# A graph network's node pass: exponential two steps ahead of the normalising, powers for two steps at once

## What was changed

ScalarE's body k now runs relu and exponential of step k+1, the normalising of step k-2 and the evacuation of step k-3 (before: normalising k-1, exponential k+1, evacuation k-1). VectorE writes rows `rr` in four slots and takes `ve`, the power and the shift once for two steps; the shift of steps k-2 and k-1 stands behind the ELU of an even step k. `to_rows` of step k-4 stands in body k (before: k-2), and GpSimd's scatter follows at step s-5 (before: s-3). In the other passes only the widths of `expo` and `lneps` and counts of shared semaphores are adapted.

```diff
 # n_scalar
+                act.wait_ge(r["nm"], k.turn(2) + 1)
                 out_wait(act, k)
                 wait(act, r["tr"], k.s - NB + 1)
                 for j in range(J):
-                    act.activation(y[:, k.slot(NB), j, :], rr[:, b, j, :], ACT.Identity, bias=nm[:, b, j:j + 1], scale=rsd[:, b, j:j + 1]).then_inc(r["y"], 1)
+                    c = k.slot(2) * J + j
+                    act.activation(y[:, k.slot(NB), j, :], rr[:, k.slot(NB), j, :], ACT.Identity, bias=nm[:, k.slot(NB) // 2, c:c + 1],
+                                   scale=rsd[:, k.slot(NB) // 2, c:c + 1]).then_inc(r["y"], 1)
...
                 def body(k):
-                    if not (k.known() and k.s == 0):
-                        normed(k.plus(-1))
                     if live(k.plus(1), NS):
                         relu_exp(k.plus(1))
-                    if not (k.known() and k.s == 0):
-                        evac(k.plus(-1))
+                    if not (k.known() and k.s < 2):
+                        normed(k.plus(-2))
+                    if not (k.known() and k.s < 3):
+                        evac(k.plus(-3))
...
 # n_gpsimd
-                    wait(pool, r["y"], J * (k.s - 1))
-                    pool.wait_ge(r["ve"], k.s + 1)
-                    pool.tensor_tensor(out=rsd[:, b, :], in0=ve, in1=expo[:, :], op=ALU.pow).then_inc(r["rs"], 1)
+                    wait(pool, r["y"], J * (2 * p - 2))
+                    wait(pool, r["nm"], p - 1)
+                    pool.wait_ge(r["ve"], p + 1)
+                    pool.tensor_tensor(out=rsd[:, p % 2, :], in0=ve, in1=expo[:, :], op=ALU.pow).then_inc(r["rs"], 1)
...
                 for s in range(NS):
-                    rstd(beat(s, NB))
-                    if s > 2:
-                        to_edges(beat(s - 3, NB))
+                    if s % 2 == 1:
+                        rstd(s // 2)
+                    if s > 4:
+                        to_edges(beat(s - 5, NB))
...
 # n_vector, body
+                    if b == 0 and not (k.known() and k.s == 0):
+                        shift(k.plus(-2))
                     v.wait_ge(r["elu"], 2 * (k.s + 1))
                     v.wait_ge(n_x[k.slot(NB)], 16 * (k.turn(NB) + USES[k.slot(NB)] + 1))
-                    wait(v, r["y"], J * (k.s - 1))
-                    v.tensor_tensor(out=rr[:, b, :, :], in0=xt[:, k.slot(NB), :, :], in1=unit, op=ALU.add).then_inc(r["r"], 1)
-                    if not (k.known() and k.s == 0):
-                        shift(k.plus(-1))
+                    wait(v, r["y"], J * (k.s - NB + 1))
+                    v.tensor_tensor(out=rr[:, k.slot(NB), :, :], in0=xt[:, k.slot(NB), :, :], in1=unit, op=ALU.add).then_inc(r["r"], 1)
...
-                    v.wait_ge(r["mv"], J * (k.s + 1))
-                    v.tensor_tensor(out=ve, in0=mv[:, b, :, 1], in1=lneps[:, :], op=ALU.add).then_inc(r["ve"], 1)
-                    if not (k.known() and k.s < 2):
-                        to_rows(k.plus(-2))
+                    if b == 1:
+                        v.wait_ge(r["mv"], J * (k.s + 1))
+                        wait(v, r["rs"], k.turn(2))
+                        v.tensor_tensor(out=ve, in0=mv[:, k.slot(NB) // 2, :, 1], in1=lneps[:, :], op=ALU.add).then_inc(r["ve"], 1)
+                    if not (k.known() and k.s < 4):
+                        to_rows(k.plus(-4))
```

More of the change, by code:

```diff
@@ L174, in gnn_program @@
         onepe = sb("onepe", [P, 1])
-        expo = sb("expo", [P, J])
-        lneps = sb("lneps", [P, J])
+        expo = sb("expo", [P, 2 * J])
+        lneps = sb("lneps", [P, 2 * J])
         bnA = sb("bnA", [P, FH])
@@ L724, in rstd @@
                 pool.wait_ge(self.s["mv"], J * (k.s + 1))
-                pool.tensor_tensor(out=self.ve, in0=self.mv[:, :, 1], in1=lneps[:, :], op=ALU.add).then_inc(self.s["ve"], 1)
+                pool.tensor_tensor(out=self.ve, in0=self.mv[:, :, 1], in1=lneps[:, 0:J], op=ALU.add).then_inc(self.s["ve"], 1)
                 wait(pool, self.s["y"], J * k.s)
                 pool.wait_ge(self.s["ve"], k.s + 1)
-                pool.tensor_tensor(out=self.rs, in0=self.ve, in1=expo[:, :], op=ALU.pow).then_inc(self.s["rs"], 1)
+                pool.tensor_tensor(out=self.rs, in0=self.ve, in1=expo[:, 0:J], op=ALU.pow).then_inc(self.s["rs"], 1)
             def scale(self, v, k, r, y):
@@ L1369, in node_pass @@
             ex = take([2, J, D])
-            rr = take([2, J, D])
+            rr = take([NB, J, D])
             y = take([NB, J, D])
             st = take([J, 6])
[L1373 to L1376, removed]
+            mv = take([2, 2 * J, 2])
+            ve = take([2 * J])
+            rsd = take([2, 2 * J])
+            nm = take([2, 2 * J])
             gap = take([1])
@@ L1381, in node_pass @@
             r = dict(nodes, **nodes2)
+            assert NS % 2 == 0 and NB == 4
             def out_wait(eng, k):
@@ L1439, in normed @@
                 def normed(k):
-                    b = k.slot(2)
-                    act.wait_ge(r["nm"], k.s + 1)
+                    act.wait_ge(r["nm"], k.turn(2) + 1)
                     out_wait(act, k)
@@ L1454, in body, with rstd @@
                 def body(k):
-                    if not (k.known() and k.s == 0):
-                        normed(k.plus(-1))
                     if live(k.plus(1), NS):
                         relu_exp(k.plus(1))
-                    if not (k.known() and k.s == 0):
-                        evac(k.plus(-1))
-                run_beats(act, NS, body, NB)
-                normed(beat(NS - 1, NB))
+                    if not (k.known() and k.s < 2):
+                        normed(k.plus(-2))
+                    if not (k.known() and k.s < 3):
+                        evac(k.plus(-3))
+                run_beats(act, NS, body, NB, peel=2 * NB)
+                for s in range(NS - 2, NS):
+                    normed(beat(s, NB))
+                    evac(beat(s - 1, NB))
                 evac(beat(NS - 1, NB))
             def n_gpsimd(pool):
-                def rstd(k):
-                    b = k.slot(2)
-                    wait(pool, r["y"], J * (k.s - 1))
-                    pool.wait_ge(r["ve"], k.s + 1)
-                    pool.tensor_tensor(out=rsd[:, b, :], in0=ve, in1=expo[:, :], op=ALU.pow).then_inc(r["rs"], 1)
+                def rstd(p):
+                    wait(pool, r["y"], J * (2 * p - 2))
+                    wait(pool, r["nm"], p - 1)
+                    pool.wait_ge(r["ve"], p + 1)
+                    pool.tensor_tensor(out=rsd[:, p % 2, :], in0=ve, in1=expo[:, :], op=ALU.pow).then_inc(r["rs"], 1)
                 def to_edges(k):
@@ L1478, in n_gpsimd @@
                 for s in range(NS):
-                    rstd(beat(s, NB))
-                    if s > 2:
-                        to_edges(beat(s - 3, NB))
-                for s in range(NS - 3, NS):
+                    if s % 2 == 1:
+                        rstd(s // 2)
+                    if s > 4:
+                        to_edges(beat(s - 5, NB))
+                for s in range(NS - 5, NS):
                     to_edges(beat(s, NB))
@@ L1496, in shift @@
                 def shift(k):
-                    b = k.slot(2)
-                    v.wait_ge(r["rs"], k.s + 1)
+                    b = k.slot(NB) // 2
+                    v.wait_ge(r["rs"], k.turn(2) + 1)
+                    wait(v, r["y"], J * (k.s - 2))
                     v.scalar_tensor_tensor(out=nm[:, b, :], in0=mv[:, b, :, 0], scalar=-1.0, in1=rsd[:, b, :], op0=ALU.mult, op1=ALU.mult).then_inc(r["nm"], 1)
@@ L1516, in body @@
                     for j in range(J):
-                        v.bn_stats(st[:, j, :], rr[:, b, j, :]).then_inc(r["st"], 1)
+                        v.bn_stats(st[:, j, :], rr[:, k.slot(NB), j, :]).then_inc(r["st"], 1)
+                    if b == 0:
+                        wait(v, r["nm"], k.turn(2) - 1)
                     v.wait_ge(r["st"], J * (k.s + 1))
@@ L1520, in body @@
                     for j in range(J):
-                        v.bn_aggr(mv[:, b, j, :], st[:, j, :]).then_inc(r["mv"], 1)
-                    v.wait_ge(r["mv"], J * (k.s + 1))
-                    v.tensor_tensor(out=ve, in0=mv[:, b, :, 1], in1=lneps[:, :], op=ALU.add).then_inc(r["ve"], 1)
-                    if not (k.known() and k.s < 2):
-                        to_rows(k.plus(-2))
[L1526 to L1529, removed]
+                        v.bn_aggr(mv[:, k.slot(NB) // 2, b * J + j, :], st[:, j, :]).then_inc(r["mv"], 1)
+                    if b == 1:
[4 more added lines that the diff above has]
+                        to_rows(k.plus(-4))
+                run_beats(v, NS, body, NB, peel=NB + 1)
+                shift(beat(NS - 2, NB))
+                for s in range(NS - 4, NS):
+                    to_rows(beat(s, NB))
             return n_sync, n_scalar, n_gpsimd, n_vector, n_tensor
@@ L1558, in last_pass @@
             r = dict(nodes, **nodes3)
-            Z = NS
+            Z, ZP = NS, NS // 2
```

(12 more changed lines are left out.)

## What the kernel has to compute

```python
# layer 2: out = segment_sum(ft[src] * alpha, dst)   (50000 x 256)
x = _layernorm(x + elu(out))          # mean, variance, (x - m) / sqrt(v + eps) per row
# layer 3 begins:
h = x @ W.T                           # (50000 x 256)
a_s = einsum('nhc,hc->nh', h, att_src)
a_d = einsum('nhc,hc->nh', h, att_dst)
```

## The kernel as it stood

| what | value |
|---|---|
| time, median of 3 | 6044.81 us |
| profiled execution, its time / span | 6047.81 / 6045.9 us |
| L1435 (once a step), first to last start | 4044.7 to 4737.8 us, 98 times: 7.145 us a step |
| 4300 to 4600 us, busy: PE / DVE / ACT / POOL | 216.81 / 239.99 / 211.99 / 214.82 us |
| 4300 to 4600 us: granted clock, DMA share, rate | 0.95, 0.94, 300 GB/s |

### Profiler output for the unedited kernel

One profiled execution on the slowest core, in us unless ns is written; L12 is line 12 of the kernel. 1 busy time (PEld: TensorE's weight loads), 2 busy tenths in 40 slices (PEclk: granted clock), 3 DMA queues, 4 the chain that ended last, 5 costly groups with the idle time before them and its releaser, 6 DMA issues. The chain is left out here.

```text
span 6045.9 us, 71391 instructions
## 1 busy us (share of the span) xinstructions
PE 4319.5 (71%) x16758; PEld 2850.1 (47%) x16758; DVE 3787.9 (63%) x10195; ACT 1979.5 (33%) x3345; POOL 3625.6 (60%) x3361
## 2 busy tenths in 40 slices
PE   1466649989999999999999777757777300036665
PEld 1344425546666666666666566655555200012222
DVE  2344435556666666666666466668878554568888
ACT  0111115532222222222222122227777300026666
POOL 2378854445555555555555566647777666657777
PEclk6778869999999999999999878779999755568888
DMA  9977779963333333333333233339999422259998
GB/s 358 382 168 146 135 165 365 366 234 122 115 115 116 121 119 120 115 115 119 118 122 102 91 121 120 120 130 298 301 297 300 156 86 85 83 179 320 317 325 279
DMA packets 497944, 1125.27 MB, mean 186 GB/s; under 512 B 165814, under 2 KB 248714, under 8 KB 497814
## 3 DMA queue, kind: packets, MB, share of 16 engines
q1 hardware_dynamic: 346380, 913.22, 44.1%
q0 software_dynamic: 113184, 174.84, 12.1%
q10 hardware_dynamic: 38250, 35.85, 2.0%
HBM read 623.20 MB, written 543.83 MB: 193 GB/s over the span
## 5 line engine op out<-in xcount | busy, mean ns | idle before, releaser
L946 PE MATMUL psum<-arena,W1b 128*128 128x512 f32 x1568 | 725.3, 605 | 0.0
L969 PE MATMUL psum<-W2b,arena 128*128 128x256 f32 x3136 | 725.2, 379 | 0.0
L734 DVE TENSOR_SCALAR arena<-arena 128x256 f32<-128x256 f32 x784 | 462.6, 651 | 302.0 <-POOL arena L729 302.0
L540 PE MATMUL psum<-arena 128*128 128x324 f32 x980 | 360.1, 535 | 362.6 <-DVE arena L460 265.1
L969 PEld LDWEIGHTS psum<-W2b,arena 128*128 128x128 f32 x3136 | 573.1, 190 | 66.3 <-issue 0.5
L1623 PE MATMUL psum<-arena,ident 128*128 128x512 f32 x784 | 428.3, 700 | 242.5 <-POOL arena L1672 238.5
L859 ACT ACTIVATE arena<-psum,hbias 128x512 f32<-128x512 f32 x392 | 269.3, 687 | 860.2 <-PE psum L946 860.2
L1426 PE MATMUL psum<-Wg,arena 128*128 128x264 f32 x1568 | 407.6, 417 | 170.5 <-ACT arena L1451 158.9
L1088 POOL DMA_INDIRECT tab<-arena,IDX x392 | 405.4, 1034 | 194.6 <-issue 117.8
L946 PEld LDWEIGHTS psum<-arena,W1b 128*128 128x128 f32 x1568 | 281.7, 189 | 429.9 <-issue 429.9
L823 POOL DMA_INDIRECT xd_d<-arena,FE x392 | 412.0, 1051 | 106.2 <-issue 105.8
(11 more groups left out here) (225 smaller groups left out, 9267.9 us busy)
## 6 DMA issues: line engine op xcount, KB each, us to landing
arena<-tab SPq DMA_DIRECT2D x194, 544.0 KB
arena<-in_x SPq DMA_DIRECT2D x194, 512.0 KB
x_d<-arena SPq DMA_DIRECT2D x194, 512.0 KB
arena<-x_d SPq DMA_DIRECT2D x194, 512.0 KB
tab<-zero SPq DMA_DIRECT2D x132, 486.0 KB
tab<-blank SPq DMA_DIRECT2D x97, 544.0 KB
h_d<-arena SPq DMA_DIRECT2D x97, 528.0 KB
arena<-h_d SPq DMA_DIRECT2D x97, 528.0 KB
```

Of the source, the lines that this page charges most:

```text
L540: last = pe.matmul(psum[:, 2 + j, 0:TW0], same[:, k.slot(2), i, j * P:(j + 1) * P], msg[:, k.slot(NX), i, :], start=(i == j), stop=(i == J ...
L734: v.tensor_scalar(y[:, j, :], r[:, j, :], self.mv[:, j, 0:1], self.rs[:, j:j + 1], ALU.subtract, ALU.mult).then_inc(self.s["y"], 1)
L946: last = pe.matmul(psum[:, BR + c % RING, :], W1b[:, f, c * P:(c + 1) * P], x1T[:, f, :], start=False, stop=(f == FH - 1))
L969: last = pe.matmul(outB(j), hid[:, c, j * P:(j + 1) * P], W2b[:, c, :], start=(c == 0), stop=(c == KH - 1))
```

## Expected

Bound: a two-step loop through SyncE's h store; 6.5 us to table-row use, then 2.1, 2.1, 1.1, 3.8 to 5 with 0.4, and 1.3, make 17.3 to 18.5 us; 138 to 193 us lost, 6195 us, range 6120 to 6260.

## Measured

Run time went up by 4.7%.

The changed kernel took 6331.68 us, the median of 8 runs (6318.55 to 6341.05), against 6044.77 us (6033.51 to 6054.63, 8 runs) of the kernel before: ratio 1.0471, 95% interval 1.0458 to 1.0485, 287 us slower.

What follows compares the result with a forecast made beforehand.

Steps and rivals of the forecast that it cites:

- new loop: Layer two's node pass: h store, loads, exponential, normalising, evacuation, products, `to_rows` span two steps, 17.3 to 18.5 us.
- the ring: The new loop of layer two's node pass: 8.65 to 9.25 us a step against 7.145, 138 to 193 us lost.
- the old loop: Layer two's node pass, ScalarE and VectorE: normalising waits 2.09 us for `shift`, which needs the exponential; the change breaks it.
- TensorE's 6.5 us: Layer two's node pass: if loads land early, transposes, evacuation and products set the step; end near 5990 us, faster 0.08.
- the lower part of the range: Layer two's node pass: of 138 to 193 us lost, the prediction took the low side, giving 6195 us.
- The products: TensorE in layer two's node pass: 3.8 to 5 us, with 0.4 us of hand-over.
- The landing: DMA in layer two's node pass: 5.05 us from first issue to table-row use, plus about 1.3 us for the h store.
- 92 steps: Layer two's node pass: some 92 of its 98 steps would each lose 1.5 to 2.1 us.

## Afterwards

### Why the direction was right and the size wrong

**Main cause: right.** The prediction was a kernel 150 us slower, from a new loop that the unchanged order of SyncE closes. The kernel became 287 us slower because the h rows that `to_rows` (VectorE's addition of the bias) writes came two steps later, while SyncE, which runs in order, still issued the loads of step k+1 only behind the store of those rows of step k-5. A ring over two steps arose: h store, x and table loads, relu and exponential, normalising, evacuation, products, `to_rows`, h store. ScalarE, which had waited for table rows in 2 steps of 98, waited in 88, and the step went from 7.145 to 9.92 us. With the store alone moved two steps later in the changed kernel the time was 6058.56 us, 1.0025 of the kernel before instead of 1.0471. With the store alone moved two steps earlier in the kernel before, which gives that kernel the same distance, the time was 6239.38 us, 1.0335 of it. Both were expected from the ring before they ran; the first ended 14 us above its range.

**That the old loop would be broken: right, and worth little.** ScalarE's normalising no longer waited for VectorE's `shift`, the small instruction that makes its bias. But the step that the prediction gave for the change without the new loop, TensorE's 6.5 us, was wrong: with the store moved out of the way the step was 7.04 us, 0.1 us less than before, which is 10 us in the pass, and the end of the pass took 42.0 us from the last relu to the last products instead of 18.6, so that the whole kernel came to 1.0025 of the old time. In 4150 to 4650 us the transfers ran at 298 GB/s there and 300 GB/s in the kernel before, at DMA shares of 0.90 and 0.94. That the transfers held both is argued from these rates and was not tried by itself; in the kernel with the later store `to_rows` also waited 18.0 us there for x stores to end, so that this store may hold the step as well.

**The size: wrong, 287 us against 150.** The prediction added the parts of the ring up to 17.3 to 18.5 us for two steps, took the lower part of the range and came to 6195 us; a traced turn took 20.43 us and the mean was 19.84. The ring was right and three terms of the sum were too small.

- The products, put at 3.8 to 5 us. In one step of each pair they took 6.55 us, since TensorE had then idled 7.1 us and the granted clock had fallen to 0.50. The 3.83 us had been read from a stretch with a granted clock of 0.95, but the new ring itself makes the gap that lowers the clock. The timeline of the kernel before had slower products too, 5.51 us after a wait of 1.92 us (the line below), and the term's upper end of 5 us left them out. That the products stand in the ring is shown by leaving half of them out: 6222.02 us.
- The landing, put at 6.3 us from the h store's issue to the use of the table rows, from two transfers at the start of the pass (5.05 us) and an estimate for the h store (1.3 us). It took 7.11 us in the traced turn. With the table load ahead of the h store and the x load, behind the same wait, it took 4.93 us from the table load's issue and the kernel 6188.59 us.
- The number of steps and the end of the pass. The forecast took 92 steps and no longer tail; the loss runs through 97, and from the last relu to the last products it is 5058.0 - 5012.5 = 45.5 us instead of 4756.4 - 4737.8 = 18.6. Most of that comes with the larger lag of the stages and not with the ring: with the store moved two steps later it was still 42.0 us.

```profile
4332.21 5.51 PE L1426 MATMUL psum<-Wg,arena 128*128 128x264 f32 x16 [1.92 <-ACT arena L1451]
```

Together: the 150 us stood for 1.63 us in 92 steps. 97 times 2.775 us is 269 us, the longer tail 27 us; the relu starts 5.6 us later, and what follows the last products is 9.2 us shorter. This gives the 292 us between the two profiled spans.

**The price of the clock: only partly shown.** With 28 constant matmuls put into TensorE's gap, ahead of the 16 of every second step, these 16 took 3.83 us again in a traced pair of steps, but the kernel only fell to 6306.6 us. Its trace shows products of 5.2 to 6.9 us in most of the other steps, and filling that ran on 2.35 us after the evacuated rows were there; a filling that costs nothing was not tried.

### What to carry to other kernels

When a stage is moved some steps later, look for every engine that runs loads and stores in one order: a load that stands behind the store of that stage is delayed with it, although no semaphore joins the two. Move the store by as many steps as the stage, or put the loads ahead of the wait for it (with the loads ahead of the store but behind the same wait, the kernel still took 6188.59 us), and count the steps between the wait and the first use of the load. When a new ring is summed, use the times that its engines will have in it: an engine that the ring leaves idle may not run at the speed read from the busy stage before.

### What the runs showed that was not expected

- With half of the products left out, the rest did not take half the time everywhere: 8 took 3.89 us at a granted clock of 0.50 and 2.05 us at 1.00, where 16 took 3.83 us at 1.00. In 4150 to 4650 us the granted clock was 0.70 with 8 products a step, 0.75 with the 16 of the changed kernel and 0.94 with the filling.
- With the store moved two steps later in the changed kernel the step was hardly shorter than before the change (7.04 against 7.145 us), although ScalarE's wait for `shift`, 106.7 us of 500 in the old order, was gone.
